# A four-layer graph network on eight cores: a new order of work on every engine, and low weights first in each split product

## The edit

Every engine's list of calls except the DMA queue's is reordered, in all layers; no call is added or dropped. `mm3` multiplies the low weights first, and then the high weights with the high and with the low data. `masked` gains a wait for the transposes that read its ring slot, since scores may now be issued ahead of them.

```diff
@@ GpSimd
             constants()
             degree_roots()
+            w4_sum()
             squares(0, 0)
             squares(0, 1)
-            w4_sum()
             all_squares(0)
+            row_norms(0)
             w3_sum()
-            row_norms(0)
             w3_less_w4()
             rstd_of(0, 0, 0)
-            x1_norm(0, 0)
             rstd_of(0, 0, 1)
-            x1_norm(0, 1)
             w5_sum()
             w1_low()
+            x1_norm(0, 0)
+            x1_norm(0, 1)
+            squares(1, 0)
             plus_bias(0, 0)
-            squares(1, 0)
             squares(1, 1)
+            all_squares(1)
             plus_bias(0, 1)
-            all_squares(1)
+            rstd_of(1, 0, 0)
             row_norms(1)
...
@@ VectorE
+                if s >= RING:
+                    dve.wait_ge(pt_ps, 2 * ((s - RING) // 2) + 2)
                 dve.wait_ge(sc_ps, s + 1)
...
             adjacency_low(0)
+            squares_copy(0)
             adjacency_low(1)
-            squares_copy(0)
             mean_0(0, 0)
             mean_0(0, 1)
+            low_flag()
+            gate_weights("w4")
             squared_sums(0, 0, 0)
-            low_flag()
-            scaled_x1(0, 0)
             squared_sums(0, 0, 1)
             flag_copy()
+            scaled_x1(0, 0)
             rel_of(1, 0)
-            gate_weights("w4")
...
@@ TensorE
-                mm(dst, w_h, m_h, start=first, stop=False, skip_group_check=again)
-                mm(dst, w_l, m_h, start=False, stop=False, skip_group_check=again)
+                mm(dst, w_l, m_h, start=first, stop=False, skip_group_check=again)
+                mm(dst, w_h, m_h, start=False, stop=False, skip_group_check=again)
                 return mm(dst, w_h, m_l, start=False, stop=last, skip_group_check=again)
...
             o_of(0, 2)
+            squares(0)
             o_of(0, 3)
-            squares(0)
             gram(1, 0)
             gram(1, 1)
+            flag()
             gram(1, 2)
             gram(1, 3)
-            flag()
-            lo_words = flag_value()
             values_0(1, 0)
             values_0(1, 1)
+            lo_words = flag_value()
             t_of(0)
...
             score(0)
             score(1)
+            score(2)
             v_of(0, 0)
-            score(2)
+            v_of(0, 1)
             score(3)
-            v_of(0, 1)
...
             score(9)
+            score(10)
             probs_T(0, 0)
+            score(11)
+            score(12)
             probs_T(0, 1)
-            score(10)
-            score(11)
             probs_T(1, 0)
```

More of the change, by code:

```diff
@@ L416, in _ @@
             degree_roots()
+            w4_sum()
             squares(0, 0)
             squares(0, 1)
-            w4_sum()
             all_squares(0)
+            row_norms(0)
             w3_sum()
-            row_norms(0)
             w3_less_w4()
             rstd_of(0, 0, 0)
-            x1_norm(0, 0)
             rstd_of(0, 0, 1)
-            x1_norm(0, 1)
             w5_sum()
             w1_low()
+            x1_norm(0, 0)
+            x1_norm(0, 1)
+            squares(1, 0)
             plus_bias(0, 0)
-            squares(1, 0)
             squares(1, 1)
+            all_squares(1)
             plus_bias(0, 1)
-            all_squares(1)
+            rstd_of(1, 0, 0)
             row_norms(1)
-            rstd_of(1, 0, 0)
             rstd_of(1, 0, 1)
             rstd_of(0, 1, 0)
+            rstd_of(0, 1, 1)
             x1_norm(1, 0)
-            rstd_of(0, 1, 1)
             x1_norm(1, 1)
             plus_bias(1, 0)
+            plus_bias(1, 1)
             wq_scaled()
-            plus_bias(1, 1)
             rstd_of(1, 1, 0)
@@ L470, in _ @@
             probabilities(9)
-            plus_const(1, 0)
-            plus_const(1, 1)
+            plus_const(0, 0)
             probabilities(10)
@@ L477, in _ @@
             probabilities(14)
+            plus_const(0, 1)
             probabilities(15)
@@ L482, in _ @@
             probabilities(19)
+            plus_const(1, 1)
             probabilities(20)
@@ L650, in _ @@
             wv0_hi()
-            values_hi(0, 0)
+            xT_hi(1, 0)
             y_hi(0, 0)
             y_hi(0, 1)
+            xT_hi(1, 1)
+            values_hi(0, 0)
             row_sum(0)
+            row_sum(1)
             values_hi(0, 1)
-            row_sum(1)
             row_sum(2)
             row_sum(3)
-            xT_hi(1, 0)
-            xT_hi(1, 1)
             rel_hi(0, 0)
@@ L673, in _ @@
             centred_squares(0, 0, 1)
-            w1_hi()
+            x1s_hi(0, 0)
+            rel_hi(1, 0)
             gate_weights("wd")
[L676 to L679, removed]
             values_hi(1, 0)
             rel_hi(1, 1)
+            x1s_hi(0, 1)
             values_hi(1, 1)
+            gate_weights("u3")
             rel_squares(1, 0)
@@ L687, in _ @@
             t_hi(0, 1)
-            gate_weights("u5")
             centred_squares(1, 0, 0)
             centred_squares(1, 0, 1)
+            x2_hi(0, 0)
+            gate_weights("u5")
             centred_squares(0, 1, 0)
-            x2_hi(0, 0)
             x2_hi(0, 1)
@@ L697, in _ @@
             a_hi(0, 0, 0)
+            a_hi(0, 0, 1)
             x1s_hi(1, 0)
-            a_hi(0, 0, 1)
             x1s_hi(1, 1)
@@ L783, in _ @@
             exponential(1)
+            exponential(2)
             v_copy(0, 1)
-            exponential(2)
             exponential(3)
@@ L792, in _ @@
             exponential(8)
+            prob_copy(1)
             exponential(9)
-            prob_copy(1)
             exponential(10)
-            exponential(11)
             x3T_hi(1, 0)
             prob_copy(2)
+            exponential(11)
             exponential(12)
@@ L801, in _ @@
             prob_copy(3)
+            x3T_hi(1, 1)
             exponential(14)
+            prob_copy(4)
             exponential(15)
-            x3T_hi(1, 1)
-            prob_copy(4)
             exponential(16)
@@ L809, in _ @@
             exponential(18)
-            exponential(19)
             qk_hi(1, 0)
             prob_copy(6)
+            exponential(19)
+            prob_copy(7)
+            qk_hi(1, 1)
             exponential(20)
             exponential(21)
-            qk_hi(1, 1)
-            prob_copy(7)
             exponential(22)
             exponential(23)
+            exponential(24)
+            prob_copy(8)
             out_hi(0)
-            prob_copy(8)
-            exponential(24)
             exponential(25)
@@ L826, in _ @@
             exponential(27)
-            prob_copy(10)
             exponential(28)
             exponential(29)
+            prob_copy(10)
             qk_hi(1, 3)
+            exponential(30)
             prob_copy(11)
-            exponential(30)
             exponential(31)
+            exponential(32)
+            exponential(33)
             out_hi(1)
             prob_copy(12)
-            exponential(32)
-            exponential(33)
             v_copy(1, 0)
@@ L841, in _ @@
             exponential(35)
+            exponential(36)
             prob_copy(14)
-            exponential(36)
+            v_copy(1, 1)
             exponential(37)
-            v_copy(1, 1)
+            exponential(38)
             prob_copy(15)
-            exponential(38)
             exponential(39)
@@ L867, in _ @@
             exponential(50)
+            prob_copy(22)
             exponential(51)
-            prob_copy(22)
             exponential(52)
@@ L874, in _ @@
             exponential(55)
+            prob_copy(24)
             out_hi(4)
-            prob_copy(24)
             exponential(56)
+            prob_copy(25)
             exponential(57)
-            prob_copy(25)
+            prob_copy(26)
             exponential(58)
             exponential(59)
-            prob_copy(26)
+            prob_copy(27)
             exponential(60)
             exponential(61)
-            prob_copy(27)
+            out_hi(5)
             exponential(62)
             exponential(63)
-            out_hi(5)
             prob_copy(28)
             prob_copy(29)
+            prob_copy(30)
             out_hi(6)
-            prob_copy(30)
             prob_copy(31)
@@ L1172, in x4_norm @@
                        ALU.subtract, ALU.mult).then_inc(x4_r[b], 1)
+            xT_lo(0, 0)
             g0_lo()
+            xT_lo(0, 1)
             wv0_lo()
-            xT_lo(0, 0)
-            xT_lo(0, 1)
-            values_lo(0, 0)
             y_lo(0, 0)
             y_lo(0, 1)
+            xT_lo(1, 0)
+            xT_lo(1, 1)
+            values_lo(0, 0)
             values_lo(0, 1)
+            degrees()
             rel_of(0, 0)
-            xT_lo(1, 0)
-            degrees()
-            xT_lo(1, 1)
+            degree_roots()
             rel_of(0, 1)
@@ L1192, in _ @@
             adjacency_low(0)
+            squares_copy(0)
             adjacency_low(1)
-            squares_copy(0)
             mean_0(0, 0)
```

(225 more changed lines are left out.)

16 lines of the change are left out of this document (6 added, 10 removed).

## The computation

```python
# layer 0: masked linear attention
rel = adj.T * (q @ k.T);  rel = rel / norm(rel, axis=2);  x = LN(x + rel @ v)
# layer 1: graph convolution
x = LN(x + norm_adj @ (x @ W1) + b1)
# layer 2: gated graph network, 3 steps
a = adj @ h;  av = concat(a, a)
z = sigmoid(av @ w3 + h @ u3);  r = sigmoid(av @ w4 + h @ u3)
hv = tanh(av @ w5 + (r * h) @ u5);  h = (1 - z) * h + z * hv
# layer 3: 8 heads of masked softmax attention, then Wo
x = LN(x + softmax(q @ k.T / sqrt(32) + (1 - adj) * -1e9) @ v @ Wo + bo)
```

## The kernel as it stood

| what | value |
|---|---|
| time, median of 3 runs | 300.65 us (300.18 to 313.52) |
| profiled execution | 300.94 us, span 299.1 us on the slowest core |
| spans of the 8 cores | 297.0 to 299.1 us |
| busy TensorE / VectorE / ScalarE / GpSimd | 276.6 / 219.9 / 162.8 / 113.7 us |
| matmuls, weight loads | 1644, 1644 |

### Its profile

One profiled execution on the slowest core, in us unless ns is written; L12 is line 12 of the kernel. 1 busy time (PEld: TensorE's weight loads), 2 busy tenths in 40 slices (PEclk: granted clock), 3 DMA queues, 4 the chain that ended last, 5 costly groups with the idle time before them and its releaser, 6 DMA issues.

```text
span 299.1 us, 4800 instructions; the slowest of 8 cores (297.0 to 299.1 us)
## 1 busy us (share of the span) xinstructions
PE 276.6 (92%) x1644; PEld 222.4 (74%) x1644; DVE 219.9 (74%) x512; ACT 162.8 (54%) x347; POOL 113.7 (38%) x137
## 2 busy tenths in 40 slices
PE   7999959688999999999999999999689999999990
PEld 7989848586888888887888887776576777666670
DVE  0369869959486847886356848978998988999665
ACT  1387467228236734273322722537797898999410
POOL 1006769933832009200000002004779654766441
PEclk9999978959999999999999999999699999999998
DMA  6998210000000000000000000058660751920012
GB/s 151 324 330 250 60 46 3 0 2 0 0 2 0 1 2 1 0 0 2 0 0 0 2 0 0 0 118 176 136 138 0 159 126 31 197 59 3 0 43 99
DMA packets 7944, 18.41 MB, mean 62 GB/s; under 512 B 1520, under 2 KB 1776, under 8 KB 7664
## 3 DMA queue, kind: packets, MB, share of 16 engines
q1 hardware_dynamic: 7920, 18.10, 23.6%
HBM read 8.66 MB, written 1.05 MB: 32 GB/s over the span
## 4 chain that ended last, share of the span: by engine, by line
PE 73%; DVE 11%; POOL 8%; issue 4%; ACT 2%; POOLq 0%; DVEq 0%; ACTq 0%
PE ps L1494 14%; PE ps L1496 13%; PE ps L1495 13%; PE ps L1753 9%; PE ps L1517 9%; PE ps L1770 4%; PE ps L1741 3%; POOL xn L352 3%; PE ps L1539 2%; DVE sc L1129 1%; PE ps L1690 1%; POOL fa L332 1%; POOL rstd L344 1%; POOL xn L359 1%; DVE ra L1007 1%
## 5 line engine op out<-in xcount | busy, mean ns | idle before, releaser
L405 POOL TENSOR_SCALAR sc<-sc,rsum 128x512 f32<-128x512 f32 x64 | 43.7, 697 | 23.3 <-DVE rsum L1135 23.3
L344 POOL TENSOR_TENSOR rstd<-veps,mhalf 128x2 f32<-128x2 f32 x16 | 11.8, 738 | 105.0 <-DVE veps L1096 93.0
L632 ACT ACTIVATE sc<-sc,nmax 128x512 f32<-128x512 f32 x64 | 45.7, 719 | 1.9 <-DVE nmax L1129 1.9
L1129 DVE CUSTOM_DVE_ANT_0 sc<-ps,mask 128x512 f32<-128x512 f32 x64 | 41.6, 683 | 1.5 <-PE ps L1496 1.5
L1753 PE MATMUL ps<-ident,sc 128*128 128x128 f32 x256 | 37.1, 286 | 3.7 <-DVE fa L1141 1.6
L1753 PEld LDWEIGHTS ps<-ident,sc 128*128 128x128 f32 x256 | 29.1, 145 | 14.2 <-issue 7.6
L1517 PE MATMUL ps<-adjT,ra 128*128 128x512 f32 x128 | 31.9, 402 | 0.4 <-DVE ra L1059 0.4
L1517 PEld LDWEIGHTS ps<-adjT,ra 128*128 128x128 f32 x128 | 24.2, 192 | 6.7 <-DVE ra L1059 0.9
L987 DVE TENSOR_TENSOR ra<-ps,ra 128x512 fp32r<-128x512 f32 x20 | 13.5, 688 | 20.3 <-ACT ra L555 20.1
L555 ACT CAST ra<-ps 128x512 fp32r<-128x512 f32 x20 | 11.4, 585 | 23.5 <-PE ps L1517 23.5
L1494 PE MATMUL ps<-ra 128*128 128x256 f32 (+2 forms) x56 | 19.9, 360 | 0.0
(11 more groups left out here) (197 smaller groups left out, 714.9 us busy)
## 6 DMA issues: line engine op xcount, KB each, us to landing
ra<-ra SPq DMA_DIRECT2D x32, 128.0 KB, 2.4
adjT<-ra SPq DMA_DIRECT2D x32, 128.0 KB, 2.4
sc<-in_w_T SPq DMA_DIRECT2D x3, 512.0 KB, 14.6
adj_n<-in_adj SPq DMA_DIRECT2D x1, 1024.0 KB, 9.8
fa<-in_x SPq DMA_DIRECT2D x2, 512.0 KB, 15.5
mask<-in_adj_T SPq DMA_DIRECT2D x1, 1024.0 KB, 17.8
mask<-in_qkv SPq DMA_DIRECT2D x1, 768.0 KB, 4.3
out<-xn SPq DMA_DIRECT2D x3, 256.0 KB, 2.1
```

The costliest lines, as they stand in the source:

```text
L344: pool.tensor_tensor(rstd[:, b, k, half(c)], veps[:, b, k, half(c)], mhalf[:, 0:2], ALU.pow).then_inc(ln_r[b], 1)
L405: pool.tensor_scalar(SC[:, s % RING], SC[:, s % RING], rsum[:, s:s + 1], 1.0, ALU.mult, ALU.mult).then_inc(nrm, 1)
L632: nc.scalar.activation(SC[:, s % RING], SC[:, s % RING], ACT.Exp, bias=nmax[:, s:s + 1], scale=-1.0, accum_out=esum[:, s:s + 1]).then_inc( ...
L1129: nc.vector.tensor_tensor_reduce(out=SC[:, s % RING], in0=ps[:, scores_of(g) + u], in1=mask[:, 2 * pair + u], scale=-1.0, scalar=3.0e38, o ...
```

## Timing with the edit

Change in run time: -4.4%.

| | before | after |
|---|---|---|
| time, median | 300.94 us | 287.75 us |
| ratio, 95% interval | | 0.9559 (0.9528 to 0.9590) |
| profiled execution / span of its slowest core | 300.94 / 299.1 us | 287.85 / 285.9 us |
| busy TensorE / VectorE / ScalarE / GpSimd | 276.6 / 219.9 / 162.8 / 113.7 us | 269.8 / 213.5 / 161.9 / 108.2 us |
| matmuls, weight loads | 1644, 1644 | 1644, 1644 |

The account below looks back on a forecast made before the run. The prediction took TensorE, never idle over the middle of the span, to set the time. Gains of 1.4 + 2.5 + 4.4 = 8.3 us at best, less 0.8 us for waits elsewhere, led to 293.1 us, range 287.5 to 299.5.

Parts of the forecast that it names:

- Two early waits and the half clock behind them: TensorE's waits for rel_of(1, 0) and all_squares(1), with slowed matmuls behind each: 8.3 us to gain at best.
- The path through the first wait: Early TensorE waits: savings of 1.4 and 2.5 us and 4.4 us of half clock were added, 8.3 us at best.
- The 2.6 us that GpSimd was to save ahead of squares(1): GpSimd: all_squares(1) ahead of plus_bias(0, 1), 1.41 us, and 1.17 us idle filled; the 2.5 us wait should vanish.
- Half of the first wait, 1.4 us: VectorE: squares(0), squares_copy(0) and row_norms(0) come earlier, shortening the chain to rel_of(1, 0); half of 2.8 us counted.
- The 0.8 us taken off for new waits: Deducted from the 8.3 us best case for waits that form elsewhere.
- The triples at nothing: Split products: weights still load once per matmul and full-clock spacing follows columns streamed, so no gain.
- Attention "moves the same work": Attention: TensorE is near full and the new order of scores and transposes moves the same work; no gain counted.
- The way to a slower time, flag() in the middle of gram(1): flag() holds later products until low_flag, keeping both half-clock stretches, while scores stall early attention: about 302 us; slower, chance 0.06.

## Afterwards

### Why the prediction came out in its range, and what it missed

Predicted were 293.1 us, in a range from 287.5 to 299.5; measured were 287.75 us, 0.25 us inside the fast end of the range. The forecast counted 8.3 us at best from two early waits of TensorE and the half clock behind them, took off 0.8 us for new waits, and counted nothing for attention and for the order within the triples.

The main cause of the outcome is the new order of layers 0 and 1: alone it made the kernel 9.2 us faster, from 300.73 to 291.51 us. On the slowest core it took away 2.2 us of one wait of TensorE and all of two more (2.5 and 1.5 us), and with them the half clock behind the two longest. The new order of attention alone gave 4.4 us, from 301.73 to 297.31 us, and the order within the triples nothing that can be measured (0.2 us, ratio 0.9989, interval 0.9977 to 1.0001). The three sum to 13.8 us; the whole change measured 13.2 us.

**Two early waits and the half clock behind them, 8.3 us at best: right in kind, and somewhat too small.** The prediction found TensorE idle for 2.8 us ahead of values_0(1, 0), which needs VectorE's masked scores, and for 2.5 us ahead of squares(1), which needs GpSimd's all_squares(1), and behind both a stretch at half clock. After the change the first wait is 0.63 us and the second is gone, and the granted clock is 1.00 from 36 to 70 us on all eight cores. Filler matmuls ahead of squares(1), with the old order, cut the idle time there from 2.48 to 0.28 us; the granted clock from 60 to 70 us was then 1.00 on all eight cores, where it had been 0.66 to 0.83, and the kernel became 2.3 us faster. So the clock's drop there came from the idle time, and the spacing of the 256-column matmuls says which of the two levels it fell to: 0.21 us for 256 columns goes with 1.2 GHz, 0.12 us with 2.4 GHz. The Trainium skill says of this in "TensorE: Matmul & The Clock Gate", section "What's actually happening", that the throttled state is the default and activity releases it. At this wait the traces of the slowest cores agree: 0.66 behind 2.48 us of idle time, 1.00 behind 0.28 us. On five of the eight cores the half clock had lasted only about half as long as on the slowest one, which the prediction read (0.83 against 0.66 over ten microseconds).

**The path through the first wait: wrong, and the sum came close partly by luck.** The prediction added 1.4 us of the first wait, 2.5 us of the second and 4.4 us of half clock, as if each set the time. Behind the first wait GpSimd set it: in the kernel before, TensorE stood idle again, for 1.48 us until 53.92 us, waiting for w1_low, the low part of layer 1's weights, which GpSimd made behind its x1_norm operations of 8.25 us. Whatever was won ahead of that would have lengthened this wait. The fillers show it: they stood in the first wait too, and on the slowest core the 24 matmuls behind it ran at full clock, yet TensorE then waited 1.73 us for w1_low and squares(1) came no sooner. So the old order with the clock held gave 2.3 us and not 4.4. The prediction used w1_low only to fill 1.17 us of GpSimd's idle time, and put TensorE's wait for it at nothing. The new order ends w1_low at 43.14 instead of 53.87 us, and the wait is gone; without that, little of what was won ahead of it could have counted.

**The 2.6 us that GpSimd was to save ahead of squares(1): too small.** all_squares(1) ended 6.1 us earlier, at 54.69 instead of 60.79 us. Of this 2.3 us are x1_norm itself, which took 5.94 instead of 8.25 us and which the prediction left as it was. GpSimd's list alone does not bring the whole gain: with it alone new, the kernel gained 3.2 us of the 9.2. squares(1) started at 56.59 instead of 60.94 us, but TensorE then waited 1.76 and 0.55 us for VectorE's norm_1, and the clock was 0.72 from 60 to 70 us. The other three engines' lists were not tried one by one.

**Half of the first wait, 1.4 us: too small.** 2.16 us of 2.79 us went on the slowest core, and as much on the others. Over the eight cores values_0(1, 0) started at 40.36 to 41.59 us before and at 38.71 to 41.53 us after, about 2 us earlier on most cores. The slowest core after gained nothing at this point: it had lost 2 us near the start, where its first weights landed late (TensorE waited 0.64 us for them, and most of the eight matmuls behind started 0.43 us apart, where another core of that run has 0.21 us).

**The 0.8 us taken off for new waits: too small.** On the slowest core TensorE's waits for VectorE between t_of(0), layer 1's first product, and the end of first_hT(0, 1), the transposes into layer 2, are 2.6 us after (0.76, 0.67 and 1.20 us). In the kernel before they were 0.8 us.

**The triples at nothing: right.** The prediction argued that weights are loaded for every matmul and that the spacing follows the columns. With the new order of the triples alone, matmuls of 512 columns start 0.23 us apart in layer 2 as before, and layer 2 took 102.74 us against 102.75; 1644 loads stand beside 1644 matmuls, so a repeated weight saved nothing. The Trainium skill has in "TensorE: Matmul & The Clock Gate", section "The mechanism", that TensorE pulls a weight load for the background weight buffer ahead of matmuls in flight. The trace agrees in so far as no load delays a matmul in these rows.

**Attention "moves the same work", no gain counted: wrong, by 4.4 us.** This is the step that failed by most. The prediction took attention as full, while the clock's line on the page stood at 6 in the slice from 209 to 217 us and TensorE was busy only 7.00 us of the ten from 208 to 218. It waited there 0.61 us for VectorE's masked scores and 0.94 and 1.30 us for the copies of earlier transposes by ScalarE and VectorE. The new order issues scores ahead of transposes and moves the second batch's x3_add ahead of the first batch's last qk_lo on VectorE; with it alone the rows count 135 matmuls in the 20 us from 208 to 228 instead of 100. It is mostly the order and not the clock: with the old order and filler matmuls there, the clock rose from 0.67 to 1.00, and the time fell by only 0.6 us.

**The way to a slower time, flag() in the middle of gram(1): it did not happen.** The fear was that TensorE's early flag matmul would hold back the score products behind it until VectorE's low_flag. flag() waited 0.29 us for low_flag on the slowest core, where it had waited 0.60 us at its old place.

The forecast of 293.1 us was 5.4 us above the measured 287.75. Attention accounts for 4.4 us of that, and layers 0 and 1 for the rest: 9.2 us alone, where 7.5 were forecast; together the parts gained 0.6 us less than each alone.

### What to carry to other kernels

An idle time of some microseconds on the engine that sets the pace can cost about as much again behind it, so list its waits with the clock of the stretch that follows, and test the two apart with filler work in the wait, and see on every core whether the wait was filled. Before you add such terms, follow the chain to the next wait: here 1.48 us for another engine stood behind the first, and nothing won ahead of it counted until that went too. And look for order gains where several engines are each nearly full and out of step, as at the start of a pipeline, not only where one wait is long.

### What the runs showed of the hardware

- GpSimd's four x1_norm operations on 128x256 took 8.25 us before and 5.94 us after, with equal shapes; with GpSimd's list alone changed they took 7.59 us. These are the slowest cores. The operations run at other times beside VectorE's work in the three orders; what makes the difference was not tried.
- At the higher clock, float32r matmuls of 256 columns started 0.12 us apart and of 512 columns 0.23 us apart, with a full 128x128 weight load each, on a chip with all eight cores at work.
- The length of a wait alone did not decide on the clock. With GpSimd's list alone changed, TensorE waited 1.82 to 1.85 us ahead of values_0(1, 0) on all eight cores; from 40 to 45 us the granted clock was then 0.66 or 0.67 on five of them and 1.00 on three.
